# Cross-attention queries and keys with tokens on partitions, block-turned weighted sum, and the first norm's statistics together

**Trace summary.** One profiled execution on the slowest core, in us unless ns is written; L12 is line 12 of the kernel. 1 busy time (PEld: TensorE's weight loads), 2 busy tenths in 40 slices (PEclk: granted clock), 3 DMA queues, 4 the chain that ended last, 5 costly groups with the idle time before them and its releaser, 6 DMA issues. The chain is left out here.

```text
span 592.3 us, 17842 instructions
## 1 busy us (share of the span) xinstructions
PE 513.5 (87%) x6242; PEld 409.9 (69%) x6243; DVE 360.9 (61%) x1291; ACT 261.7 (44%) x728; POOL 277.8 (47%) x274
## 2 busy tenths in 40 slices
PE   2267989999999999999998947999999999999930
PEld 1145777888888888888887745777777777777720
DVE  4726788899888988889875883333333333333325
ACT  2264446645576455755564520334334433443310
POOL 1422126444563446534464243466665565666640
PEclk9969999999999999999997998999999999999985
DMA  8811103222132222323127012587766666666569
GB/s 259 248 43 56 58 19 95 94 76 72 71 103 85 85 71 73 104 76 94 49 95 225 12 67 87 105 157 156 140 107 106 108 113 109 108 102 117 93 128 341
DMA packets 57013, 63.79 MB, mean 108 GB/s; under 512 B 7793, under 2 KB 51057, under 8 KB 56817
## 3 DMA queue, kind: packets, MB, share of 16 engines
q1 hardware_dynamic: 42208, 42.50, 24.2%
q0 software_dynamic: 14448, 19.31, 19.3%
q10 hardware_dynamic: 288, 1.05, 0.5%
HBM read 34.61 MB, written 28.23 MB: 106 GB/s over the span
## 5 line engine op out<-in xcount | busy, mean ns | idle before, releaser
L1604 PE MATMUL scores<-up_s,xn1T 128*128 x316 | 106.7, 460 | 0.7 <-ACT xn1T L730 0.7
L527 POOL DMA_INDIRECT acc<-cosT,sinT x40 | 62.5, 1563 | 58.3 <-DMA acc<-cosT,sinT 27.0
L1613 PE MATMUL scores<-down_s,xn2T 88*128 x316 | 82.1, 382 | 0.6 <-ACT xn2T L738 0.6
L1189 DVE TENSOR_TENSOR xn<-xn,scores 128x176 f32<-128x176 f32 x79 | 26.7, 338 | 89.3 <-ACT xn L734 89.3
L490 POOL TENSOR_TENSOR kT<-kr,ks 128x256 f32<-128x256 f32 x16 | 11.6, 726 | 134.3 <-DVE ks L1092 134.3
L527 POOL DMA_INDIRECT acc<-cosT,probT x39 | 60.8, 1558 | 28.5 <-DVE cosT L1194 13.9
L1604 PEld LDWEIGHTS scores<-up_s,xn1T 128*128 128x128 f32 x316 | 53.7, 190 | 17.7 <-issue 0.9
L1613 PEld LDWEIGHTS scores<-down_s,xn2T 88*128 88x128 f32 x316 | 53.7, 190 | 6.1 <-issue 1.0
L738 ACT ACTIVATE xn2T<-scores 88x256 f32<-88x256 f32 x79 | 30.0, 380 | 56.6 <-PE scores L1620 56.6
L734 ACT ACTIVATE xn<-scores 128x176 f32<-128x176 f32 x79 | 25.1, 318 | 64.7 <-PE scores L1604 64.7
L550 ACT ACTIVATE lnv<-mv 128x1 f32<-128x1 f32 x48 | 9.5, 199 | 92.3 <-DVE mv L755 91.0
(11 more groups left out here) (219 smaller groups left out, 1153.4 us busy)
## 6 DMA issues: line engine op xcount, KB each, us to landing
up_s<-in_upw SPq DMA_DIRECT2D x16, 352.0 KB
sinT<-routed SPq DMA_DIRECT2D x40, 136.5 KB, 2.2
probT<-routed SPq DMA_DIRECT2D x39, 136.5 KB, 2.6
acc<-zeros SPq DMA_DIRECT2D x34, 128.0 KB
down_s<-in_downw SPq DMA_DIRECT2D x16, 176.0 KB
routed<-pad SPq DMA_DIRECT2D x17, 136.5 KB
xn3T_all<-acc SPq DMA_DIRECT2D x4, 512.0 KB, 5.4
out<-xres SPq DMA_DIRECT2D x4, 512.0 KB, 4.2
```

Of the source, the lines that this page charges most:

```text
L527: pool.indirect_dma_start(acc[k % 2], bass.IndirectOffsetOnAxis(ap=xg[k][:, D:D + 1].bitcast(I32), axis=0), y[k], None, compute_op=ALU.add ...
L1189: dve.tensor_tensor(act_, sil, SB[0][:, INTER:2 * INTER], op=ALU.mult).then_inc(S["a_done"], 1)
L1604: last = pe.matmul(SB[0][:, 0:2 * INTER], xgT[:, h * P:h * P + P], up_s[:, bass.ds(e, 1), h, :].rearrange("p a n -> p (a n)"), start=h == ...
L1613: last = pe.matmul(SB[1 + 2 * (k % 2)][:, 0:D], aT[:, h, :], down_s[:, bass.ds(e, 1), h, :].rearrange("p a n -> p (a n)"), start=h == 0, s ...
```

**Starting point.**

| what | value |
|---|---|
| median of 3 runs | 595.69 us (595.54 to 596.71) |
| profiled execution, its own time | 594.18 us |
| span of the profile | 592.3 us |
| TensorE matmul busy over the span | 513.5 us (87%) |
| VectorE, ScalarE, GpSimd busy | 360.9, 261.7, 277.8 us |
| 100 to 200 us: TensorE, VectorE, ScalarE, GpSimd busy | 97.55, 88.38, 54.94, 48.63 us |
| 150 to 250 us: TensorE's waits for others | 1.4 us in 5 waits, all for VectorE's product of the shared expert |
| start to start of the second scores (line 1252) in the loop | 199.96 to 218.81 us, 18.85 us |
| 360 to 580 us (routed experts): TensorE busy | 204.41 us of 220 |

**Task.**

```python
def apply_axial_rope(x, pos):
    b, n, h, d = x.shape                       # d = 8, two positions, half = 2
    freqs = ROPE_BASE ** (-jnp.arange(half) / half)
    ang = pos[..., :, None] * freqs
    cos, sin = jnp.cos(ang)[:, :, None, :, :], jnp.sin(ang)[:, :, None, :, :]
    xr = x.reshape(b, n, h, p, half, 2)
    x1, x2 = xr[..., 0], xr[..., 1]
    out = jnp.stack([x1 * cos - x2 * sin, x1 * sin + x2 * cos], axis=-1)
    return out.reshape(b, n, h, d)

q = apply_axial_rope((x @ Wq).reshape(b, n, 32, 8), pos_map)
k = apply_axial_rope(k.reshape(b, ctx_n, 32, 8), ctx_pos_map)
w = softmax(einsum('bqhd,bkhd->bhqk', q, k) / sqrt(8))
attn = einsum('bhqk,bkhd->bqhd', w, v).reshape(b, n, 256) @ Wout + bout

x = x + self_attention(layernorm(x))
x = x + cross_attention(layernorm(x), ctx, pos, pos)
x = x + experts(layernorm(x))
# router: scores = softmax(xt @ gate_w.T); best 2 of 4 groups; top 4; weights divided by their sum
```

**Modification.** Queries and keys are computed with tokens on partitions (the activations are the stationary operand, one plain weight matrix moves), rotated there in three VectorE passes against tables of 128 x 4 x 16, and then turned by TensorE and evicted by ScalarE. The tables are made from 32 rows of positions that TensorE turns at the start. The weighted sum's value block carries two columns of ones beside its sixteen value columns; its result is turned in 32 x 32 blocks by VectorE, divided, and turned back. The statistics of the first norm of tiles 2 to 15 are computed in one go in step 0 and their reciprocal roots in step 1. The router drops the division by the softmax sum and puts that sum into the last denominator. In GpSimd's order the block of keys comes after the two residual additions.

```diff
-        xwq_s = sb("xwq_s", [P, C2, 2, D])
-        xwk_s = sb("xwk_s", [P, 2, D])
+        xwq_s = sb("xwq_s", [P, C2, D])
+        xwk_s = sb("xwk_s", [P, D])
-        cosT = sb("cosT", [P, TOK])
-        sinT = sb("sinT", [P, TOK])
+        cosq = sb("cosq", [P, 4, T])
+        sinq = sb("sinq", [P, 4, T])
+        nsin = sb("nsin", [P, 4, T])
...
                 if live(0):
                     pool.wait_ge(S["ks_done"], n + 1)
-                    pool.tensor_tensor(kT[:], kr[:], ks[:], op=ALU.add).then_inc(S["kT_done"], 1)
-                    pool.wait_ge(S["kT_done"], n + 1)
+                    pool.tensor_tensor(kr[:], kr[:], ks[:], op=ALU.add).then_inc(S["ksum_done"], 1)
+                if more(n):
+                    if first(n - 1):
+                        pool.wait_ge(S["c1_in"], 176)
+                    next_xbo(n + 1)
+                if live(1):
+                    next_xbout(b)
+                if live(0):
+                    pool.wait_ge(S["kT_ev"], n + 1)
                     if not first(n):
                         pool.wait_ge(S["turned_done"], n)
                     pool.tensor_tensor(kblk[:].rearrange("p f b h k -> p (f b) h k"),
...
                 if live(3):
                     scatter(d)
-                if more(n):
-                    if first(n - 1):
-                        pool.wait_ge(S["c1_in"], 176)
-                    next_xbo(n + 1)
-                if live(1):
-                    next_xbout(b)
...
+            act.wait_ge(S["angle_step"], 7)
+            act.activation(rest, angle, ACT.Abs).then_inc(S["table_step"], 1)
+            act.activation(sinq[:], angle, ACT.Sin).then_inc(S["table_step"], 1)
+            act.activation(nsin[:], angle, ACT.Sin, scale=-1.0).then_inc(S["table_step"], 1)
+            act.wait_ge(S["table_step"], 1)
+            act.activation(cosq[:], rest, ACT.Sin, scale=-1.0, bias=1.5707963267948966).then_inc(S["table_step"], 1)
...
-            def denominators(t):
-
-                act.wait_ge(S["av_done"], t + 1)
-                if not first(t):
-                    act.wait_ge(S["o2T_ev"], t)
-                act.activation(lden[:], B4[:, D:2 * D], ACT.Ln).then_inc(S["lden_done"], 1)
-                act.wait_ge(S["lden_done"], t + 1)
-                act.activation(rden[:], lden[:], ACT.Exp, scale=-1.0).then_inc(S["rden_done"], 1)
...
+            def rotated_keys(t):
+
+                act.wait_ge(S["kTp_done"], t + 1)
+                if not first(t):
+                    act.wait_ge(S["kblk_done"], t)
+                act.activation(kT[:].rearrange("p f q -> p (f q)"), B7[:, D:2 * D], ACT.Copy).then_inc(S["kT_ev"], 1)
+
+            def rotated_queries(t):
+
+                act.wait_ge(S["qTp_done"], t + 1)
+                if not first(t):
+                    act.wait_ge(S["turned_done"], t)
+                act.activation(qT[:].rearrange("p f q -> p (f q)"), B6[:, D:2 * D], ACT.Copy).then_inc(S["qT_ev"], 1)
...
-                if more(n):
-                    rsqrt(0, n + 1)
...
+                if n == 0:
+                    rsqrt(0, 1)
+                if n == 1:
+                    rsqrt_rest()
...
-                if first(a):
-                    act.wait_ge(S["angle_step"], 6)
-                    act.activation(sinT[:], angle, ACT.Sin, scale=freq[:, 1:2]).then_inc(S["table_step"], 1)
...
-                if first(a):
-                    act.activation(posb, angle, ACT.Abs).then_inc(S["table_step"], 1)
...
-            R = 13
+            R = 11
...
+            def stats_rest():
+
+                dve.wait_ge(S["c1_in"], 176)
+                for t in range(2, T):
+                    ln_stats(0, t)
+                for t in range(2, T):
+                    ln_aggregate(0, t)
+
+            def ln_rest():
+
+                var, rs, nt0, nt1 = mv_x[:, 2:T, 1], rs_x[:, 2:T], nt_x[:, 0, 2:T], nt_x[:, 1, 2:T]
+                dve.wait_ge(S["rs00"], 3)
+                dve.scalar_tensor_tensor(nt0, var, EPS, rs, ALU.add, ALU.mult).then_inc(S["nt0"], 1)
+                dve.wait_ge(S["nt0"], 5)
+                dve.scalar_tensor_tensor(nt1, nt0, -0.5, rs, ALU.mult, ALU.mult).then_inc(S["nt0"], 1)
+                dve.wait_ge(S["nt0"], 6)
+                dve.scalar_tensor_tensor(rstd_x[:, 2:T], nt1, 1.5, rs, ALU.add, ALU.mult).then_inc(S["rstd0"], 1)
...
-                dve.reciprocal(lrs[:], lsum[:]).then_inc(S["r_step"], 1)
...
-                dve.tensor_scalar(prb[:], lex[:], lrs[:], None, ALU.mult).then_inc(S["r_step"], 1)
...
             def weighted_sum(c):
 
                 dve.wait_ge(S["av_done"], c + 1)
-                dve.wait_ge(S["rden_done"], c + 1)
+                dve.transpose(avT[:].rearrange("p b r -> p (b r)"), B4[:]).then_inc(S["avT_step"], 1)
+                dve.wait_ge(S["avT_step"], 3 * c + 1)
+                dve.reciprocal(rden[:], avT[:, :, 16:18]).then_inc(S["avT_step"], 1)
+                dve.wait_ge(S["avT_step"], 3 * c + 2)
+                dve.tensor_tensor(o2.rearrange("p (b h d) -> p b h d", h=2, d=HD),
+                                  avT[:, :, 0:16].rearrange("p b (h d) -> p b h d", d=HD),
+                                  rden[:, :, :, None].to_broadcast([P, 16, 2, HD]), op=ALU.mult).then_inc(S["avT_step"], 1)
+                dve.wait_ge(S["avT_step"], 3 * c + 3)
                 if not first(c):
                     dve.wait_ge(S["wout_done"], c)
-                dve.tensor_tensor(lden[:], B4[:, D:2 * D], rden[:], op=ALU.mult).then_inc(S["newton_step"], 1)
-                dve.wait_ge(S["newton_step"], 2 * c + 1)
-                dve.scalar_tensor_tensor(lden[:], lden[:], -2.0, rden[:], ALU.add, ALU.mult).then_inc(S["newton_step"], 1)
-                dve.wait_ge(S["newton_step"], 2 * c + 2)
-                dve.scalar_tensor_tensor(o2T[:], B4[:, 0:D], -1.0, lden[:], ALU.mult, ALU.mult).then_inc(S["o2T_ev"], 1)
+                dve.transpose(o2T[:], o2).then_inc(S["o2T_ev"], 1)
...
             def rope(bank, r, s_, t, s_name):
-                both = bank[:].rearrange("p (f v q) -> p f v q", f=2, v=2)
-                tab = lambda x: x[:, None, bass.ds(t * P, P)].to_broadcast([P, 2, P])
-                dve.tensor_tensor(r[:], both[:, :, 0, :], tab(cosT), op=ALU.mult)
-                dve.tensor_tensor(s_[:], both[:, :, 1, :], tab(sinT), op=ALU.mult).then_inc(S[s_name], 1)
+                of = lambda x: x.rearrange("p (g a e) -> p g a e", a=4, e=2)
+                tab = lambda x: x[:, None, :, t].to_broadcast([P, HEADS, 4])
+                dve.tensor_tensor(of(r[:]), of(bank[:, 0:D]), cosq[:, None, :, t, None].to_broadcast([P, HEADS, 4, 2]), op=ALU.mult)
+                dve.tensor_tensor(of(s_[:])[:, :, :, 0], of(bank[:, 0:D])[:, :, :, 1], tab(nsin), op=ALU.mult)
+                dve.tensor_tensor(of(s_[:])[:, :, :, 1], of(bank[:, 0:D])[:, :, :, 0], tab(sinq), op=ALU.mult).then_inc(S[s_name], 1)
...
-                    for o, weights in ((0, lambda cc: vblk[:, s_, cc, :]), (D, lambda cc: onesblk[:, cc % 2, :])):
-                        o += P * f + SEQ * s_
-                        for half in range(2):
-                            for j in range(4):
-                                cc = 8 * f + 2 * j + half
-                                last = pe.matmul(B4[32 * j:32 * j + 32, o:o + SEQ], weights(cc), probT[:, cc, q],
-                                                 start=half == 0, stop=half == 1)
+                    for half in range(2):
+                        for j in range(4):
+                            cc = 8 * f + 2 * j + half
+                            last = pe.matmul(B4[32 * j:32 * j + 32, D * f:D * f + D].rearrange("p (b h t) -> p b h t", h=2, t=32)
+                                             [:, 2 * s_:2 * s_ + 2, half, :], vblk[:, s_, cc, :], probT[:, cc, q],
+                                             start=True, stop=True)
...
             def queries():
 
-                for f in range(2):
-                    for v in range(2):
-                        o = (2 * f + v) * P
-                        for h in range(C2):
-                            last = pe.matmul(B6[:, o:o + P], xwq_s[:, h, v, f * P:f * P + P], xn2T[:, h * P:h * P + P],
-                                             start=h == 0, stop=h == 1)
+                for h in range(C2):
+                    last = pe.matmul(B6[:, 0:D], xn2T[:, h * P:h * P + P], heads_last(xwq_s[:, h, :]), start=h == 0, stop=h == 1)
                 last.then_inc(S["q_done"], 1)
+
+            def rotated_queries(t):
+
+                pe.wait_ge(S["qsum_done"], t + 1)
+                transpose2(B6[:, D:2 * D], qs).then_inc(S["qTp_done"], 1)
+
+            def rotated_keys(t):
+
+                pe.wait_ge(S["ksum_done"], t + 1)
+                transpose2(B7[:, D:2 * D], kr).then_inc(S["kTp_done"], 1)
...
                     transpose2(B6, xn2).then_inc(S["xn2Tp_done"], 1)
+                    if live(3) and not first(d):
+                        pe.wait_ge(S["slotE_done"], d)
```

(55 more changed lines are left out.)

199 lines of the change are left out of this document (89 added, 110 removed).

**After the run.** The edit saved 2.5% of the run time.

The kernel after the change takes 580.95 us (580.06 to 582.57), beside 595.72 us for the kernel before in the same runs: a ratio of 0.9752, 95% interval 0.9724 to 0.978, 14.8 us faster. The prediction said 571.5 us, so the direction and the range hold, and of 24 us forecast 9 are missing. The profiled execution took 581.8 us by its own time, with a span of 580.0 us. Single executions differ by more than a microsecond, so the two spans (12.3 us apart) tell where the time went, and the medians how much it was.

The account below looks back on a forecast made before the run. TensorE was taken to set the loop's pace, with VectorE close behind. 1.2 us times sixteen tiles (19 us) plus 5 us at the start summed to 24 us, giving 571.5 us, range 563 to 582 us.

Parts of the forecast that it names:

- 24 us forecast: Whole kernel: 19 us gained in the token-tile loop plus 5 us at the start, giving 571.5 us.
- a fifth of TensorE's gain to be lost in waits: Loop over sixteen token tiles: of 1.5 us per tile off TensorE, 1.2 us comes through, 19 us in all.
- TensorE's relief: Per tile: queries save 0.98 us, keys 0.49, ones matmuls 0.88; four turns add 0.84; net 1.5 of 18.85 us.
- strongest way to a slower kernel: Loop: VectorE's new chain and the query turns hold up scores, 0.3 us more per tile, 600 us; slower given 0.05.
- Net 0.8 us less: VectorE per tile: statistics and small steps save about 1.6 us, rotation adds 0.3 us, weighted sum adds 0.45 us.
- not 0.45: VectorE per tile: block turn, reciprocal, product and second turn replace three 0.42 us passes, estimated 0.45 us more.
- Net 5 us gained: Start: without the large tables' work the fold ends some 8 us earlier, but statistics precede the first residual sum.
- The fourteen tiles' statistics, put at 8.3 us: Start: statistics of fourteen tiles, 14 x 0.59 us = 8.3 us, stand ahead of the first residual sum.
- The routed experts after 345 us are untouched.: After the token-tile loop, which takes the first 345 us: the change does not act on the routed experts.

**Why the prediction was right in its direction and 9 us off.**

**The main cause.** The kernel went from 595.72 to 580.95 us. By two profiles, 12.3 us apart, the start gave 7.9 us, eleven steady loop steps 10.3 us, the filling of the pipeline took 4.7 us back and the end 1.2 us. The start is shorter since the large rotation tables are no longer made there: leaving their making out of the kernel before brought 8.15 us at the same place. In the loop TensorE sets the pace in both kernels. It was busy for 18.48 of 18.84 us per step and is now busy for 16.85 of 17.95 us: 1.63 us of work went, 0.74 us of waiting came, and the step fell by 0.9 us. Before, TensorE waited 0.3 us per step for VectorE's product of the shared expert; now it waits 0.5 us for VectorE's sum of the rotated queries and 0.4 us for VectorE's copy of the third norm.

**What VectorE's relief is worth.** Of the 0.9 us, 0.6 came while VectorE's busy time stood still: with the first norm's statistics put back into the loop TensorE had the same 16.86 us of work, VectorE 16.45 us (before the change 16.54 us), and the step was 18.25 us (583.29 us in all). Taking the statistics out gave the other 0.3 us, since TensorE's wait for the queries' sum fell from 0.8 to 0.5 us. Alone it is worth nothing: with only the statistics moved in the kernel before, VectorE had 0.84 us less per step, TensorE's work and wait stayed as they were, and the step stayed at 18.84 us (597.55 us).

**"I expect a fifth of TensorE's gain to be lost in waits: 1.2 us times sixteen, 19 us."** TensorE's relief was sized about right, 1.6 us against 1.5 us per step (turned queries and keys alone gave 0.4 us where the forecast has 0.6, the new sum on top of them 1.2 us where it has 0.9). The loss in waits is the term that was mis-sized: 0.74 of 1.63 us, nearly half, so 0.9 us came through and not 1.2 us. And it came in eleven steady steps and not in sixteen: 10.3 us in place of 19. A wait for VectorE of 0.3 us per step in the kernel before did not tell how much longer the waits would be once TensorE had less to do. How much of a relief is lost depends on where in the step it lies. Without the ones matmuls in the kernel before TensorE had 0.8 us less per step, its wait for the shared expert's product rose from 0.3 to 1.0 us, and the step stayed at 18.82 us (594.32 us in all). Half of those matmuls stood behind the work that VectorE needs for that product, so their time could only turn into waiting. The other half let VectorE begin 0.41 us earlier, and a sum on VectorE, which now lay under an addition of GpSimd, took 0.4 us longer (1.02 us against 0.64 us).

**The parts do not add.** Turned queries and keys alone made the step 0.67 us longer (599.79 us in all), the new weighted sum alone 0.14 us longer (600.18 us), and both together 0.59 us shorter (583.29 us). With turned queries ScalarE has one more eviction between the values' matmuls and the denominators' log and exponential, and VectorE waited 1.3 us per step for the denominators; before it waited 0.2 us. VectorE then came later to its addition of the shared expert's result, and TensorE stood still for 0.55 us ahead of the values' matmul, where it does not wait in the kernel after. The new sum does away with this trip through ScalarE and with matmuls: put onto the turned queries it took 1.2 us of work per step off TensorE, and the step fell by 1.3 us. In all it is worth 19 us there (600.26 us with the old sum and the table loaded early, 580.95 us with the new). The forecast's strongest way to a slower kernel, that the turns of the queries hold up the scores, has the right size for the turned queries alone, but by the waits it was the denominators that came late.

**VectorE's "Net 0.8 us less".** Measured 0.84 us, but two of its terms were off, in opposite directions. The new sum costs 0.7 us more and not 0.45: from the start of its block turn to the end of its second turn 2.04 us, against 1.34 us for the three old passes. The reciprocal of 32 columns took 0.35 us of it. The other way went what the forecast left out: the change moved two additions of GpSimd ahead of its block of keys. Before, VectorE's sum of the rotated queries began 0.25 us ahead of the first of these additions and took 0.62 us on average, and its product for the slots lay under the key block and took 0.46 us. Now they take 0.42 and 0.21 us, 0.45 us less per step. The Trainium skill, "SBUF — State Buffer", section "Who interferes with whom", says that a VectorE instruction with two SBUF inputs contends with a GpSimd instruction that reads SBUF, and that one with at most one SBUF input, outside the two-port modes, does not. The traces agree: with the new sum alone the product of two SBUF tensors took 0.84 us beside GpSimd's work, and the same product took 0.42 us in the changed kernel. Without the ones matmuls a product that reads one input from PSUM kept its 0.41 us under both additions. That the new order of GpSimd brought the 0.45 us is read from the timelines; the order was not tried alone.

**"Net 5 us gained", at the start.** The mechanism held, and the term was too small: the first residual sum began 7.84 us earlier. The fourteen tiles' statistics, put at 8.3 us, took 5.6 us, for they overlap, and most of that lay in time in which VectorE waited anyway; without them the start was only 1.5 us earlier.

**What the sum did not have: the filling.** 4.7 of these 7.9 us were given back over the next three steps. While the pipeline fills, TensorE has little else to do and stands still for 3.3, 2.0 and 2.9 us until the rotated queries are summed. Then the granted clock is 0.50 to 0.59, so about the level of 1.2 GHz, where it was 1.00 before, and the same 32 score matmuls take 2.01, 1.90 and 2.01 us in place of 1.12 us each time. It is the turned queries that cost this: with turned queries and keys alone 6.1 us of a lead of 9.5 us were lost in these three steps, while the kernel before without its tables lost none of its 8.15 us there and had 7.6 us left at tile 15. The longer score matmuls make up 2.6 us; how the rest divides between wait and clock was not measured apart.

**"The routed experts after 345 us are untouched."** They are, but the drain ahead of them gave nothing: from the scores of tile 15 to the first routed rows 68.5 us before and 68.7 us after, though it holds less work. The lead grew to 15.3 us and fell again to 13.2 us over the last two tiles of the shared expert. In this stretch the granted clock was lower after (0.77 against 0.89 in thirty like microseconds), and for the last tile but one the six matmuls of the shared expert's down projection took 2.93 us against 1.56 us.

**Errors that offset.** By these profiles the forecast of 24 us was 2.9 us too low at the start and 8.7 us too high in the loop, and it had no term for the 4.7 us of the filling and the 1.2 us of the end. The measured time lies 1 us inside the upper end of the range, and a start sized right would have put the forecast further off.

**Open.** Without the ones matmuls the collision with GpSimd grew; had it not, the shared expert's product would have started about 0.4 us earlier, so by an estimate from these rows at most half of TensorE's 0.8 us would have come through. No run shows it. One of the waits that is left in the changed kernel, 0.42 us per step for the copy of the third norm, stands behind a VectorE instruction that takes 0.80 us while GpSimd adds the keys and 0.41 us elsewhere in the step; moving that addition was not tried. Nor is it settled where the new sum alone loses the 4.0 us behind the loop.

**What to carry to other kernels.**

A busy share of 97% names the pacer, but not how much of its relief comes through. Mark the places where the pacer waits for another engine, and ask for each piece of work that goes whether it lies ahead of what that other engine needs or behind it; what lies behind only lengthens the wait. Neither the pacer's relief (1.6 us) nor the other engine's (0.1 us without the statistics, 0.84 us with them) was the gain (0.6 and 0.9 us). Count the steps that are steady: the filling and the drain of a software pipeline have other limits, and a longer chain costs most where there is no other work to hide it. Before parts of a change are judged one by one, look for a trip between engines that one part lengthens and another removes: here each of two parts was a loss alone, and together they gave most of the gain in the loop.

**What the runs showed of the hardware.**

VectorE's instructions of 128 x 256 with both inputs in SBUF took 0.42 us alone. Beside GpSimd's additions and copies they took 0.62, 0.84 and 1.02 us, and a product that was made to read both inputs from SBUF took 1.53 us on average (1.79 us in most steps). Not each overlap costs as much: in the kernel before, the second pass of the denominators began 0.13 us before the end of such an addition and took 0.43 us. The position in the step decides, so an edit that shifts VectorE by 0.4 us can change the cost of an instruction that it doesn't touch: the queries' sum went from 0.64 to 1.02 us that way.

A table load on ScalarE took 1.28 us, and the next activation started about 0.02 us behind it (load at 201.47 us, log at 202.77 us). The Trainium skill, "ScalarE: Activation LUTs", section "What ACT_TABLE_LOAD costs", has about 1283 ns for the load and a drain of about 1380 ns beside it. The load agrees; of the drain nothing shows in these stretches, and the measurement decides. With the old sum on turned queries, moving one load out of the way of the denominators gave 1.2 us per step.

VectorE's reciprocal of 32 columns took 0.353 us and that of one column 0.16 us, 6 ns per column more, while a turn of 512 columns took 0.708 us and one of 256 columns 0.445 us, about 1 ns per column.
